# An earlier long root on POOL in the prologue, and the last two additions on DVE instead of POOL

## The chip, the cores and the metric

One of the eight cores of a Trainium2 chip runs the kernel. The metric is the time of one execution on the device, in microseconds (us), as the median of several runs. PE is the matrix engine (TensorE), DVE the vector engine, ACT the scalar engine, POOL the GpSimd engine, and SP the engine that here issues all transfers. Each engine takes its own list of instructions in order, and they meet through semaphores.

## The reference, cut to what matters

Input `x` has 8 batches of 256 rows of 128 values. Two residual stages run one after the other:

```
x = x + _layernorm(_L0_attn_ref(_layernorm(x, axis=-1), ...), axis=-1)     # stage A
x = x + _layernorm(_L0_ffn_ref(_layernorm(x, axis=-1), ...), axis=-1)      # two layers, then the final norm
```

In stage A, queries and keys are divided by their norms, head by head, before the exponential features:

```
qkv = x @ Wqkv + bqkv
xn = x / jnp.maximum(jnp.linalg.norm(x, axis=-1, keepdims=True), 1e-12)    # x: q or k, 16 heads of 8 values
proj = jnp.einsum('bhtd,rhdm->rbhtm', xn, omega)
arg = jnp.clip(proj * sqrt_2s - s, -20.0, 20.0)
feat = jnp.exp(arg) / np.sqrt(M).astype(np.float32)
```

A causal linear attention over 64 features a head follows, then an output projection. The second stage is two transformer layers (local attention, then a gated feed-forward part), and a last layer norm whose result is added to the output of stage A. The change touches the start of stage A and that last addition. Everything is computed in 32-bit floats.

## The kernel before, in words

The whole working set stays in SBUF. `x1` holds the residual stream as 16 tiles of 128 rows, two tiles for each batch; `UPS` is 2, `BATCH` is 8. The order of every engine is written out by hand, and PSUM is five fixed places: `wide[0..2]` of 1024 columns and `bank[0..1]` of 512.

**Stage A** walks over batches g and, in each, over four quarters j of the heads (t = 4g + j), one function `a_step(g)` on each of PE, ACT and DVE. What a batch needs ahead of its quarters is made up to three batches earlier: layer norm (`x_stats` on DVE, `x_rstds` on POOL, `x_normalised` on DVE, `x_turned` on PE, `x_turned_out` on ACT), the projection (`a_qkv` on PE, `a_biased` on DVE), and the head norms: `a_squares` on ACT (L638), `a_squared_norms` on DVE (L944, result `a_ss`), then the inverse root on POOL (`a_head_norms`, L490 to 492: one power of 128x64 values at L480 and a minimum at L482, result `a_rn`), `a_normalised` on DVE (result `a_qkn`), `a_qk_turned` on PE and `a_qkT_out` on ACT. Then come, for each quarter, `a_features` (PE, L1362), `a_features_exp` (ACT, L649), `a_features_clip` (DVE, L961), `a_scores` (PE, L1385), `a_scores_diag` and `a_scores_off` (DVE and ACT) and `a_values` (PE, L1415).

The norms of batch 0 are inverted by six short DVE instructions (`a_norms_inverted`); those of batches 1 to 7 by POOL. Of batch 1 the order is: DVE issues `a_biased(1)` (L1083) behind the constants of the features (L1076 to L1080, which ends with the semaphore `feat_bias_ready`) and behind `x_stats(2)`; ACT squares it; DVE reduces it (L1091) behind `x_normalised(2)` and two small steps that end in the semaphore `prep_done`. On POOL, `for b in range(1, FRONT): x_rstds(b)` (L519) stands ahead of `a_head_norms(1)` (L522), with `FRONT` = 4, so the statistics of batch 3 are awaited first. In `a_step(0)`, DVE uses the result at j == 2 (`turn_at(0)` is 2): `a_normalised(1)`, `a_squared_norms(2)`, `x_normalised(3)`, clip, diagonal.

**The end.** In the last feed-forward part of the second layer, DVE adds the product of batch b and computes `f_stats(b)`; POOL's `f_root(b)` (L572) raises the variances to the power -0.5 (L474, L476) and, for batches 0 to 4, makes a shift from it (L578, L581), with which ACT writes `f_y` (`f_scaled`). For batches 5 to 7 DVE writes `f_y` (`f_normalised`, L1245, two instructions at L891). `f_y` lies in the buffer of `xn`. POOL's `f_added(b)` (L584, L590) adds `x1`, one instruction of 128x256 values. SP issues the eight stores of `result` in order of batch (L457 to L460), each behind the semaphore of its addition, and waits for all of them.

## Time and profile before

| what | us |
|---|---|
| median of 3 runs | 524.53 (524.46 to 525.29) |
| the profiled execution's own time | 525.19 |
| its span, first to last instruction | 523.4 |
| PE busy | 481.6 (92%) |
| DVE busy | 443.0 (85%) |
| ACT busy | 334.6 (64%) |
| POOL busy | 252.3 (48%) |
| mean granted PE clock, share of full speed | 0.991 |

The profile comes from one execution. Its own time is 1.8 us over its span, and 0.66 us over the median. Busy time is the sum over instructions of an engine. A busy share near 100% says that an engine is rarely idle on average; it does not say which engine ends the wait at a given place. For this, the timeline of a stretch is read: each row has its start and duration, and in brackets the idle time of the engine before it and what ended that.

### The profile page before, as it was taken

What the parts mean: (1) busy time and instruction counts of PE and PEld (TensorE: products, weight loads), DVE (VectorE), ACT (ScalarE), POOL (GpSimd) and SP (SyncE); (2) the same over time, 40 slices, a digit from 0 to 9 for tenths busy, and PEclk for the clock granted to TensorE, in tenths of its full rate; (3) what the DMA queues carried; (4) which work ended last, traced back from release to release, by engine and by line L of the source; (5) the groups of instructions that cost most, each with busy time, mean ns of one, the idle gap of its engine ahead of it and who ended that gap; (6) DMA issues with size and microseconds to landing.
All of it is one profiled execution on the core that took longest, in us unless ns stands there. A gap on an engine that the chain in (4) does not pass through costs nothing.

```text
span 523.4 us, 13813 instructions
## 1 busy us (share of the span) xinstructions
PE 481.6 (92%) x5324; PEld 355.6 (68%) x5324; DVE 443.0 (85%) x935; ACT 334.6 (64%) x775; POOL 252.3 (48%) x232
## 2 busy tenths in 40 slices
PE   7679998999998789899999999988999999999993
PEld 3356665656655557677777789856787777778992
DVE  6757779787889999999999867699999999995775
ACT  3436555545454568687888774458788888876352
POOL 4586886696615534343434333243342433422376
PEclk9989999999999999999999999999999999999997
DMA  6400000000000101121212202001121311211002
GB/s 175 135 1 3 2 1 2 2 1 3 2 1 1 43 22 43 26 47 27 48 27 46 47 10 83 1 20 43 23 46 25 94 43 29 48 36 22 4 11 71
DMA packets 21837, 17.19 MB, mean 33 GB/s; under 512 B 9698, under 2 KB 17292, under 8 KB 21772
## 3 DMA queue, kind: packets, MB, share of 16 engines
q1 hardware_dynamic: 21772, 16.31, 12.7%
q8 instruction: 43, 0.70, 0.5%
q14 instruction: 22, 0.18, 0.1%
HBM read 5.69 MB, written 1.05 MB: 13 GB/s over the span
## 4 chain that ended last, share of the span: by engine, by line
PE 44%; POOLq 20%; DVE 14%; issue 12%; POOL 5%; ACT 3%; DVEq 1%; DMA 1%; SPq 0%; ACTq 0%
POOLq L481 17%; PE wide L1521 7%; PE wide L1667 5%; PE bank L1632 4%; PE wide L1547 4%; PE wide L1611 4%; PE wide L1580 4%; PE bank L1521 3%; DVE b_ra L1134 2%; PE bank L1622 2%; DVE b_qk_rot L876 2%; PE wide L1598 2%; PE bank L1598 2%; PE wide L1677 2%; ACT b_p L755 2%
## 5 line engine op out<-in xcount | busy, mean ns | idle before, releaser
L480 POOL TENSOR_TENSOR b_rn<-b_ss,power 128x16 f32<-128x16 f32 x32 | 93.4, 2919 | 154.4 <-DVE b_ss L1127 154.4
L755 ACT ACTIVATE b_p<-wide,b_mx 128x128 f32<-128x128 f32 x256 | 69.5, 382 | 44.7 <-DVE b_mx L1150 44.7
L480 POOL TENSOR_TENSOR a_rn<-a_ss,power 128x64 f32<-128x64 f32 x7 | 74.4, 10636 | 22.5 <-DVE a_ss L944 22.5
L1521 PE MATMUL wide<-b_wqkv,hT 128*128 128x512 f32 x126 | 66.4, 616 | 3.8 <-DVE b_ra L876 2.9
L1385 PE MATMUL wide<-a_f 64*128 64x128 f32 x768 | 52.8, 285 | 7.2 <-issue 5.1
L1385 PEld LDWEIGHTS wide<-a_f 64*128 64x128 f32 x768 | 46.9, 192 | 18.1 <-issue 16.8
L624 ACT ACTIVATE a_S<-wide 128x512 f32<-128x512 f32 x32 | 19.1, 597 | 49.5 <-PE wide L1385 49.5
L1547 PEld LDWEIGHTS wide<-ident,b_qk_rot 128*128 128x128 f32 x256 | 29.1, 141 | 25.6 <-DVE b_qk_rot L876 15.8
L1667 PE MATMUL wide<-c_hT,c_w 128*128 128x256 f32 x192 | 46.4, 379 | 0.0
L1150 DVE TENSOR_REDUCE b_mx<-wide 128x8 f32<-128x1024 f32 x32 | 39.0, 1219 | 5.4 <-PE wide L1580 4.2
L1127 DVE TENSOR_REDUCE b_ss<-b_sq 128x16 f32<-128x1024 f32 x32 | 39.0, 1219 | 5.2 <-ACT b_sq L731 2.4
L876 DVE TENSOR_TENSOR a_S<-wide,causal 128x1024 f32<-128x1024 f32 x32 | 39.0, 1219 | 3.8 <-PE wide L1385 3.8
L649 ACT ACTIVATE a_exp<-wide,feat_bias 128x1024 f32<-128x1024 f32 x32 | 35.6, 1114 | 10.2 <-PE wide L1362 9.9
L1632 PEld LDWEIGHTS bank<-b_wo,b_oT 128*128 128x128 f32 x256 | 33.0, 191 | 13.0 <-issue 11.5
L876 DVE TENSOR_TENSOR b_rb<-wide,t_sin 128x512 f32<-128x512 f32 x63 | 40.4, 681 | 0.7 <-ACT b_sq L727 0.7
L876 DVE TENSOR_TENSOR b_ra<-wide,t_cos 128x512 f32<-128x512 f32 x63 | 40.3, 680 | 0.0
L1547 PE MATMUL wide<-ident,b_qk_rot 128*128 128x128 f32 x256 | 33.7, 275 | 6.8 <-DVE b_qk_rot L876 6.2
L876 DVE TENSOR_TENSOR b_qk_rot<-b_ra,b_rn 128x1024 f32<-128x1024 f32 x32 | 39.2, 1224 | 0.2
L1134 DVE TENSOR_TENSOR b_ra<-b_ra,b_rb 128x1024 f32<-128x1024 f32 x32 | 38.9, 1215 | 0.1
L1667 PEld LDWEIGHTS wide<-c_hT,c_w 128*128 128x128 f32 x192 | 34.2, 190 | 3.9 <-issue 0.5
L1611 PE MATMUL wide<-b_v,b_pT 128*64 128x65 f32 x512 | 36.8, 225 | 0.0
L1611 PE MATMUL wide<-b_vb,b_pT 128*64 128x65 f32 x512 | 36.8, 225 | 0.0
(167 smaller groups left out, 1106.6 us busy)
## 6 DMA issues: line engine op xcount, KB each, us to landing
b_vb<-b_v SPq DMA_DIRECT2D x64, 130.0 KB, 2.4
b_wqkv<-L_ffn_wqkv SPq DMA_DIRECT2D x2, 768.0 KB, 5.2
result<-xn SPq DMA_DIRECT2D x8, 128.0 KB, 1.8
xs<-xs SPq DMA_DIRECT2D x32, 31.8 KB
c_w<-L_ffn_w SPq DMA_DIRECT2D x4, 170.5 KB
x<-L_attn_x SPq DMA_DIRECT2D x1, 512.0 KB, 5.3
b_wo<-L_ffn_wo SPq DMA_DIRECT2D x2, 256.0 KB, 6.1
x<-L_attn_x SPq DMA_DIRECT2D x2, 128.0 KB, 2.4
```

The lines of the kernel that those rows point to most:

```text
L480: G.tensor_tensor(out, x, power[:, 0:1].broadcast_to(list(out.shape)), ALU.pow)
L481: pool.drain()
L755: last = nc.scalar.activation(b_p[:, h], wide[2][:, h * KEYS:(h + 1) * KEYS], ACT.Exp, bias=b_mx[:, h:h + 1], scale=-1.0)
L876: return V.tensor_tensor(out, a, b, ALU.mult)
L1127: V.tensor_reduce(out=b_ss[:], in_=b_sq[:].rearrange(heads, d=DIM), axis=AXX, op=ALU.add).then_inc(b_ss_ready, 1)
L1134: V.tensor_tensor(b_ra[:], b_ra[:], b_rb[:], ALU.add).then_inc(rot_sum, 1)
L1385: return T.matmul(where, f[rows, r, 1, keys * P:(keys + 1) * P], f[rows, r, 0, queries * P:(queries + 1) * P], start=True, stop=True)
L1521: return T.matmul(out, hT[:, i // UPS % 2, at:at + P], b_wqkv[:, a * INNER:(a + 1) * INNER], start=True, stop=True)
L1547: last = T.transpose(out[:, c * P:(c + 1) * P], b_qk_rot[:, at:at + P], ident[:])
L1611: last = T.matmul(wide[0][w * WIN:(w + 1) * WIN, at:at + VCOL], b_pT[:, r * HP + k, w * WIN:(w + 1) * WIN], (b_vb, b_v)[w][:, u, h, :], st ...
L1632: last = T.matmul(bank[1][:, 0:CH], b_oT[:, k], b_wo[:, k], start=k == 0, stop=k == HP - 1)
L1667: last = T.matmul(wide[g][:, c * SEQ:(c + 1) * SEQ], c_w1[:, g, c * P:(c + 1) * P], c_hT[:, m % 2], start=True, stop=True)
```

## The change

Prologue:

- DVE: `a_biased(1)` moves up to right behind `a_normalised(0)`, ahead of the constants of the features. `a_squared_norms(1)` moves up to behind `x_stats(2)`; `x_normalised(2)` moves down behind the last constants; `x_stats(3)` moves down behind the first clip. A small copy and its semaphore `prep_done` go away.
- ACT: both first exponentials run ahead of the copy `x_turned_out(2)`; PE: `a_features(1)` runs ahead of `x_turned(2)`, which now writes `bank[0]` and not `wide[2]`.
- POOL: `a_head_norms(1)` runs ahead of `x_rstds(3)`.

End:

- POOL: the roots of the last two batches run one behind the other, ahead of the additions of batches 4 and 5; POOL no longer adds batches 6 and 7.
- DVE: a new function `f_summed(b)` adds batches 6 and 7, each behind its `f_normalised(b)`, and counts up a semaphore `f_last`, on which SP waits for its last two stores.

```
             for f in range(PARTS):
                 here = slice(f * TILES // PARTS, (f + 1) * TILES // PARTS)
-                sp.wait_ge(f_ready, f + 1)
+                if f < BATCH - 2:
+                    sp.wait_ge(f_ready, f + 1)
+                else:
+                    sp.wait_ge(f_last, f - (BATCH - 2) + 1)
                 sp.dma_start(ov[:, here, :], f_y[:, here, :]).then_inc(out_stored, 16)
...
-            for b in range(1, FRONT):
+            for b in range(1, FRONT - 1):
                 x_rstds(b)
             a_head_norms(1)
+            x_rstds(FRONT - 1)
...
-            for b in range(BATCH - 4, BATCH):
-                f_root(b)
-                f_added(b - 2)
-            for b in range(BATCH - 2, BATCH):
-                f_added(b)
+            f_root(BATCH - 4)
+            f_added(BATCH - 6)
+            f_root(BATCH - 3)
+            f_added(BATCH - 5)
+            f_root(BATCH - 2)
+            f_root(BATCH - 1)
+            f_added(BATCH - 4)
+            f_added(BATCH - 3)
...
             a_squares(1)
+            a_features_exp(0)
+            a_features_exp(1)
             x_turned_out(2)
-            act.wait_ge(prep_done, 1)
-            a_features_exp(0)
             for g in range(BATCH - 1):
                 a_step(g)
...
             a_normalised(0)
+            a_biased(1)
             then(mult(feat_sel[:, 1], quad_t[:, 1], node_sel[:]))
             then(V.tensor_reduce(out=feat_bias[:], in_=feat_sel[:], axis=AXX, op=ALU.add))
...
             x_stats(2)
-            a_biased(1)
+            a_squared_norms(1)
             then(mult(feat_sel[:, 0], quad_t[:, 2], node_sel[:]))
             then(V.tensor_reduce(out=feat_sel[:, 1, 0:1], in_=feat_sel[:, 0], axis=AXX, op=ALU.add))
+            dve.wait_ge(feat_ends_exp, 1)
+
+            then(mult(feat_ends[:], feat_ends[:], feat_sel[:, 1, 0:1].broadcast_to([P, 2])))
             x_normalised(2)
-            dve.wait_ge(feat_ends_exp, 1)
-
-            then(mult(feat_ends[:], feat_ends[:], feat_sel[:, 1, 0:1].broadcast_to([P, 2])))
-            V.tensor_copy(quad_t[:, 5], quad_t[:, 4]).then_inc(prep_done, 1)
-            a_squared_norms(1)
+            a_features_clip(0)
             x_stats(3)
             dve.wait_ge(x_loaded[3], 16)
             dve.wait_ge(const_loaded, CONST_LOADS * 16)
-            a_features_clip(0)
...
+                def f_summed(b):
+                    here = slice(b * UPS, (b + 1) * UPS)
+                    dve.drain()
+                    V.tensor_tensor(f_y[:, here, :], f_y[:, here, :], x1[:, here, :], ALU.add).then_inc(f_last, 1)
...
             f_stats(BATCH - 1)
-            for b in range(BATCH - 3, BATCH):
+            f_normalised(BATCH - 3)
+            for b in range(BATCH - 2, BATCH):
                 f_normalised(b)
+                f_summed(b)
...
             a_features(0)
-            x_turned(2, wide[2][:, 0:512])
+            a_features(1)
+            x_turned(2, bank[0][:])
```

In each of these fences one row is one instruction, or several alike: line, operation, output<-inputs, size.

On POOL, in the prologue, before: the power of 128x64 values (`a_rn`) stands behind three pairs that make `x_rstd` for batches 1 to 3.

```order
L474 TENSOR_TENSOR x_st<-x_st,power 128x2
L476 TENSOR_TENSOR x_rstd<-x_st,power 128x2
L474 TENSOR_TENSOR x_st<-x_st,power 128x2
L476 TENSOR_TENSOR x_rstd<-x_st,power 128x2
L474 TENSOR_TENSOR x_st<-x_st,power 128x2
L476 TENSOR_TENSOR x_rstd<-x_st,power 128x2
L480 TENSOR_TENSOR a_rn<-a_ss,power 128x64
L482 TENSOR_SCALAR a_rn<-a_rn 128x64
```

Now the same stretch of POOL:

```order
L477 TENSOR_TENSOR x_st<-x_st,power 128x2
L479 TENSOR_TENSOR x_rstd<-x_st,power 128x2
L477 TENSOR_TENSOR x_st<-x_st,power 128x2
L479 TENSOR_TENSOR x_rstd<-x_st,power 128x2
L483 TENSOR_TENSOR a_rn<-a_ss,power 128x64
L485 TENSOR_SCALAR a_rn<-a_rn 128x64
L477 TENSOR_TENSOR x_st<-x_st,power 128x2
L479 TENSOR_TENSOR x_rstd<-x_st,power 128x2
```

The third pair of `x_rstd` has moved behind the first `a_rn` pair and stands ahead of the second one.

On DVE, in the prologue, before: from the copy that releases `feat_bias_ready` (L1080) to the squared norms of batch 1 (`a_ss`) and the statistics of batch 3.

```order
L1080 COPY quad_t<-quad_t 128x2
L884 BN_STATS x_st<-x 128x6 x2
L887 BN_AGGR x_st<-x_st 128x2 x2
L930 TENSOR_TENSOR a_qk<-wide,a_bqkv 128x256 x2
L936 TENSOR_TENSOR a_vz<-wide,a_bqkv 128x16x8 x2
L876 TENSOR_TENSOR feat_sel<-quad_t,node_sel 128x2
L1085 TENSOR_REDUCE feat_sel<-feat_sel 128x1
L891 TENSOR_SCALAR xn<-x,x_st,x_rstd 128x128 x2
L876 TENSOR_TENSOR feat_ends<-feat_ends,feat_sel 128x2
L1090 COPY quad_t<-quad_t 128x2
L944 TENSOR_REDUCE a_ss<-a_sq 128x64
L884 BN_STATS x_st<-x 128x6 x2
```

Now, from the normalised queries and keys of batch 0 (`a_qkn`):

```order
L881 TENSOR_TENSOR a_qkn<-a_qk,a_rn 128x256 x2
L935 TENSOR_TENSOR a_qk<-wide,a_bqkv 128x256 x2
L941 TENSOR_TENSOR a_vz<-wide,a_bqkv 128x16x8 x2
L881 TENSOR_TENSOR feat_sel<-quad_t,node_sel 128x2
L1083 TENSOR_REDUCE feat_bias<-feat_sel 128x2
L1084 TENSOR_SCALAR quad_t<-feat_bias 128x1
L1085 TENSOR_SCALAR quad_t<-feat_bias 128x1
L1086 COPY quad_t<-quad_t 128x2
L889 BN_STATS x_st<-x 128x6 x2
L892 BN_AGGR x_st<-x_st 128x2 x2
L949 TENSOR_REDUCE a_ss<-a_sq 128x64
```

Between the copy that releases `feat_bias_ready` (now L1086) and the reduction to `a_ss` only the statistics of batch 2 are left; the two pairs of `a_biased(1)` (`a_qk`, `a_vz`) stand ahead of that copy.

On POOL, at the end, before: the last roots (`f_st`, `f_rstd`) and additions (`xn`), from the addition of batch 3.

```order
L590 TENSOR_TENSOR xn<-xn,x 128x256
L474 TENSOR_TENSOR f_st<-f_st,power 128x2
L476 TENSOR_TENSOR f_rstd<-f_st,power 128x2
L590 TENSOR_TENSOR xn<-xn,x 128x256
L474 TENSOR_TENSOR f_st<-f_st,power 128x2
L476 TENSOR_TENSOR f_rstd<-f_st,power 128x2
L590 TENSOR_TENSOR xn<-xn,x 128x256
L474 TENSOR_TENSOR f_st<-f_st,power 128x2
L476 TENSOR_TENSOR f_rstd<-f_st,power 128x2
L590 TENSOR_TENSOR xn<-xn,x 128x256 x3
```

Now, from the addition of batch 3:

```order
L594 TENSOR_TENSOR xn<-xn,x 128x256
L477 TENSOR_TENSOR f_st<-f_st,power 128x2
L479 TENSOR_TENSOR f_rstd<-f_st,power 128x2
L594 TENSOR_TENSOR xn<-xn,x 128x256
L477 TENSOR_TENSOR f_st<-f_st,power 128x2
L479 TENSOR_TENSOR f_rstd<-f_st,power 128x2
L477 TENSOR_TENSOR f_st<-f_st,power 128x2
L479 TENSOR_TENSOR f_rstd<-f_st,power 128x2
L594 TENSOR_TENSOR xn<-xn,x 128x256 x2
```

The two last roots are adjacent, two additions follow them, and two are gone; DVE has these at its end, each behind a pair of normalising instructions:

```order
L896 TENSOR_SCALAR xn<-xs,f_st,f_rstd 128x128 x4
L1258 TENSOR_TENSOR xn<-xn,x 128x256
L896 TENSOR_SCALAR xn<-xs,f_st,f_rstd 128x128 x2
L1258 TENSOR_TENSOR xn<-xn,x 128x256
```

## Rows read from the trace of the kernel before

**Rows 1.** Page, costliest groups: busy, mean ns, then idle before

```profile
L480 POOL TENSOR_TENSOR a_rn<-a_ss,power 128x64 f32<-128x64 f32 x7 | 74.4, 10636 | 22.5 <-DVE a_ss L944 22.5
```

**Rows 2.** Timeline, prologue: start us, us, engine, line, what [idle before]

```profile
15.77 0.17 DVE L1080 COPY quad_t<-quad_t 128x2 f32<-128x2 f32 x1
...
16.08 0.58 ACT L624 ACTIVATE a_qkT<-bank 128x512 f32<-128x512 f32 x1
...
16.57 0.72 DVE L930 TENSOR_TENSOR a_qk<-wide,a_bqkv 128x256 f32<-128x256 f32 x2
...
17.32 0.63 ACT L638 ACTIVATE a_sq<-a_qk 128x512 f32<-128x512 f32 x1 [0.66 <-DVE a_qk L930]
...
17.60 0.15 DVE L876 TENSOR_TENSOR feat_sel<-quad_t,node_sel 128x2 f32<-128x2 f32 x1
...
18.76 0.68 DVE L944 TENSOR_REDUCE a_ss<-a_sq 128x64 f32<-128x512 f32 x1
...
19.28 1.11 ACT L649 ACTIVATE a_exp<-wide,feat_bias 128x1024 f32<-128x1024 f32 x1
...
20.57 0.81 POOL L476 TENSOR_TENSOR x_rstd<-x_st,power 128x2 f32<-128x2 f32 x1
...
21.23 10.52 POOL L480 TENSOR_TENSOR a_rn<-a_ss,power 128x64 f32<-128x64 f32 x1
...
21.40 1.60 PE L1385 MATMUL wide<-a_f 64*128 64x128 f32 x24
```

**Rows 3.** Timeline, batch 0 of stage A, third and fourth quarter

```profile
31.93 0.38 POOL L482 TENSOR_SCALAR a_rn<-a_rn 128x64 f32<-128x64 f32 x1 [0.18 <-issue]
...
32.40 0.76 DVE L876 TENSOR_TENSOR a_qkn<-a_qk,a_rn 128x256 f32<-128x256 f32 x2 [3.95 <-issue]
...
33.30 0.63 PE L1349 MATMUL bank<-ident,a_qkn 128*128 128x128 f32 x4 [2.41 <-DVE a_qkn L876]
...
33.84 10.58 POOL L480 TENSOR_TENSOR a_rn<-a_ss,power 128x64 f32<-128x64 f32 x1 [1.53 <-DVE a_ss L944]
...
36.22 2.93 PE L1385 MATMUL wide<-a_f 64*128 64x128 f32 x24 [0.46 <-issue]
```

**Rows 4.** Windows: stretch, busy of PE, PEld, DVE, ACT, POOL, clock, DMA

```profile
35.00:35.50 0.50, 0.50 (x4) 0.00 (x0) 0.50 (x1) 0.00 (x0) 0.50 (x1) 1.00 0.00 0
...
38.50:39.00 0.50, 0.50 (x9) 0.50 (x8) 0.00 (x0) 0.00 (x0) 0.50 (x1) 0.50 0.00 0
```

**Rows 5.** Timeline, batch 1 of stage A, second quarter

```profile
45.04 0.76 DVE L876 TENSOR_TENSOR a_qkn<-a_qk,a_rn 128x256 f32<-128x256 f32 x2 [0.41 <-POOL a_rn L482]
...
47.53 1.22 DVE L876 TENSOR_TENSOR a_S<-wide,causal 128x1024 f32<-128x1024 f32 x1
...
48.62 1.51 PE L1415 MATMUL wide<-a_S,a_vz 128*32 128x256 f32 x32
```

**Rows 6.** Timeline, end of the program

```profile
516.48 0.80 POOL L476 TENSOR_TENSOR f_rstd<-f_st,power 128x2 f32<-128x2 f32 x1
...
517.88 0.33 DVE L891 TENSOR_SCALAR xn<-xs,f_st,f_rstd 128x128 f32<-128x128 f32 x1
...
518.18 0.70 POOL L476 TENSOR_TENSOR f_rstd<-f_st,power 128x2 f32<-128x2 f32 x1
...
518.85 1.40 POOL L590 TENSOR_TENSOR xn<-xn,x 128x256 f32<-128x256 f32 x2
...
519.58 0.76 DVE L891 TENSOR_SCALAR xn<-xs,f_st,f_rstd 128x128 f32<-128x128 f32 x1
...
520.42 0.72 POOL L590 TENSOR_TENSOR xn<-xn,x 128x256 f32<-128x256 f32 x1 [0.16 <-DVE xn L891]
...
521.16 0.37 SPq L460 DMA_DIRECT2D result<-xn  x1
```

**Rows 7.** Transfers of 518.0 to 519.3 us, busy tenths in 40 slices

```profile
DMA  0000000000000000000000002489897999898954
```

**Rows 8.** Timeline, DVE: an addition of 128x256, both inputs in SBUF

```profile
68.56 0.43 DVE L1001 TENSOR_TENSOR x<-x,a_y 128x256 f32<-128x256 f32 x1
```

More of the change, by code:

```diff
@@ L223, in build @@
         feat_ends_exp = sem("feat_ends_exp")
-        prep_done = sem("prep_done")
         masks_ready = sem("masks_ready")
@@ L314, in build @@
         f_ready = sem("f_ready")
+        f_last = sem("f_last")
         FEAT_LOADS = A_R + 2
@@ L670, in a_step @@
                     t = 4 * g + j
-                    if t == 0:
-                        a_features_exp(1)
                     if j == 0 and g:
@@ L692, in x_turned_out @@
                 act.wait_ge(xnT_all_ps, b + 1)
-                where = (wide[0][:, 0:SEQ], wide[0][:, 512:512 + SEQ], wide[2][:, 0:SEQ])[b] if b < 3 else bank[0][:, 0:SEQ]
+                where = (wide[0][:, 0:SEQ], wide[0][:, 512:512 + SEQ])[b] if b < 2 else bank[0][:, 0:SEQ]
                 copy(xt(xnT_all, b, 0, UPS), where.rearrange("p (i t) -> p i t", t=P)).then_inc(xnT_all_sb, 1)
@@ L1082, in _ @@
             x_stats(2)
-            a_biased(1)
+            a_squared_norms(1)
             then(mult(feat_sel[:, 0], quad_t[:, 2], node_sel[:]))
             then(V.tensor_reduce(out=feat_sel[:, 1, 0:1], in_=feat_sel[:, 0], axis=AXX, op=ALU.add))
-            x_normalised(2)
             dve.wait_ge(feat_ends_exp, 1)
             then(mult(feat_ends[:], feat_ends[:], feat_sel[:, 1, 0:1].broadcast_to([P, 2])))
-            V.tensor_copy(quad_t[:, 5], quad_t[:, 4]).then_inc(prep_done, 1)
-            a_squared_norms(1)
+            x_normalised(2)
+            a_features_clip(0)
             x_stats(3)
@@ L1445, in a_step @@
                     t = 4 * g + j
-                    if t == 0:
-                        a_features(1)
-                    elif j % 2 == 0:
+                    if t and j % 2 == 0:
                         a_values(t - 2)
```

## The prediction

> **What bounds the kernel now.** I read the page first. Its costliest groups show the long root of stage A: seven powers of 128x64 values on POOL, 10.6 us each [rows 1]. All other engines overlap with them, so the question is where one of them waits for the end of such a power. The chain of waits runs through POOL in the whole of stage A, but it only follows POOL's own row of work back; it does not say who else stood still. So I went to the timeline of the prologue and of the first two batches. The reader should see two things there. First, what the power of batch 1 waits for: it starts at 21.23, although its input, the reduction at 18.76, is done at 19.44; POOL was waiting for the statistics of batch 3 and then making their root until 21.38 [rows 2]. Second, who waits for its end: after the minimum at 31.93, DVE starts with 3.95 us and PE with 2.41 us of idle time behind it [rows 3]. This is a pure wait for POOL. One batch later DVE has 0.41 us of idle time at the same place [rows 5]; in the later batches I found none that POOL's power ends. So only the first root that POOL makes there is exposed.
>
> Last I read the end. The last store leaves at 521.16, right behind POOL's addition of batch 7 (520.42, 0.72 us) [rows 6]. It ends a line on POOL: root, addition, root, three additions.
>
> **The change, part by part.**
>
> *The long root starts sooner.* `a_biased(1)` goes ahead of the copy that releases ACT. It takes 17.60 - 16.57 = 1.03 us of DVE [rows 2], so the copy goes from 15.77 to 16.80. ACT's copy of the turned queries and keys comes 0.31 us after it, as now: 17.11 to 17.69. The square (0.63 us) follows at once, since its input was ready long before: done at 18.3. DVE reduces about 0.1 us later, 18.4 to 19.1; in between it has only the statistics of batch 2, which end near 17.6. POOL's power starts at about 19.15 instead of 21.23: **2.1 us sooner**. The root of `x_rstd(2)` moves by the same 1.03 us and ends at 18.8, ahead of it.
>
> *What is moved past.* `x_rstds(3)` now lies between the first two long roots. The pair takes from 20.23 to 21.38, 1.15 us; the second of its two instructions has a row [rows 2]. Behind the first long root POOL has been idle for 1.53 us, waiting for DVE [rows 3], so it fits. DVE turns to `x_normalised(3)` only when that reduction is done, which is when the second power starts; the pair is done by then too. Cost nothing; if the pair took longer than 1.53 us, each further us would come off.
>
> *The features of batch 0.* They go down the same path as the copy: `a_features(0)` starts 1.03 us later. In return the first exponential no longer stands behind `x_normalised(2)`, its transposes and ACT's copy. It needs about 1.2 us from the start of its matmuls, so it starts near 18.95 against 19.28 [rows 2], a gain of 0.3 us, which the transposes of `x_turned(2)`, now ahead of the first scores, take back. The first scores stay near 21.4 [rows 2]. Nothing is lost there as long as PE is through its third scores by 31; before, this was 33.30 - 2.41 = 30.9 [rows 3].
>
> *What then ends last.* The minimum goes from 31.93 to 29.85, DVE from 32.40 to 30.3, and PE's transposes from 33.30 to 31.2, 0.3 us behind its own end of work. So nearly the whole 2.1 us reaches PE; the second long root moves with it.
>
> *PE's clock.* Between 35.0 and 39.0 the granted clock goes from 1.00 to 0.50, that is from 2.4 to 1.2 GHz [rows 4]. Before it fell, PE had stood idle for 2.41 us, and for 0.46 us more ahead of the scores [rows 3]. The 24 matmuls that take 1.60 us in the prologue [rows 2] take 2.93 us there [rows 3]: 1.33 us. With the wait of 2.41 us cut to 0.3 I take it that the clock does not fall. Not all of this comes through: DVE would come to `a_normalised(2)` 0.41 + 1.33 = 1.74 us ahead of the root, and that block, up to the diagonal that ends at 48.75, is tied to POOL and moves by 2.1 only. PE needs that diagonal for the second half of its values, 0.75 us behind 48.62, that is at 49.37 [rows 5]. Slack 0.6, less 0.1 for the semaphore: **0.5 us** come through. From batch 2 on, engines work at the same distances as before, and the weights were loaded early, so a shift of 2.6 us stays to the end.
>
> The Trainium skill (TensorE: Matmul & The Clock Gate, Part 1: The HAM clock gate (the "warmup" mystery)) says that the slow level is the default and activity lifts it, and that the window of observation runs free of the kernel's start. By that the fall could be absent in some executions before, and after the change it could come earlier, in the new gap of PE from 16.0 to 17.7. By the page, then, 0.5 us is a matter of the execution.
>
> *How the executions agree with it.* The profiled one took 525.19, 0.66 us over the median of 524.53. The fall is worth 0.5 us; I guess that the runs near 524.5 didn't have it. They gain 2.1 us in the prologue, the profiled one 2.6.
>
> *The end.* The root of batch 6 stays at 516.48. The root of batch 7 no longer waits for an addition of 0.7 us: its power starts at 517.50, not 518.18 [rows 6]. POOL then adds batches 4 and 5 from 518.17 to 519.57, so store 5 leaves as now, about 519.6. DVE: batch 6 normalised by about 517.9 (0.33 us an instruction beside no addition), summed in 0.43 us [rows 8], by 518.4. Batch 7 follows beside POOL's two additions, where an instruction takes 0.76 and not 0.33 us [rows 6]: 518.4 to about 519.8, then the sum: 520.3. SP issues stores in order, 0.37 us each [rows 6]; so store 6 leaves at 520.0 and store 7 at 520.4, against 521.16: 0.76 us. But one store keeps the transfer engines busy for at least 16 slices of 0.0325, 0.52 us [rows 7], and three now come within 0.8 us; spaced by 0.57 us the last one counts as leaving at 520.75: 0.4 us. Between these I take **0.6 us**, the middle. Bounds: 0.9 if everything overlaps (DVE alone at 520.3), 0.2 if POOL's and DVE's additions shut each other out and each must run alone (0.43 us for the first sum, 0.33 us twice, are then inserted ahead of or behind POOL's 1.4 us, which moves the last sum to about 520.95).
>
> That last bound is what the Trainium skill's rule would give (SBUF — State Buffer, Who interferes with whom): a DVE instruction with two inputs in SBUF and a GpSimd one that reads SBUF block each other for the whole instruction. The 0.76 us next to POOL's additions agree in direction.
>
> *Sum.* Against the profiled execution: 525.19 - 2.6 - 0.6 = 522.0. Against the median: 524.53 - 2.1 - 0.6 = 521.8. I forecast **521.9 us**, 0.5% faster. About 0.2%, 1 us, is what a measurement of this kernel can tell from no change.
>
> **The rivals.**
>
> *A: PE becomes the last one at the third quarter (chance 0.12).* The first scores come later than 21.4, by up to the 1.03 us of the moved path, or the clock falls in the new gap between 16.0 and 17.7 and again later. PE has only 0.3 us to give at 31.2; each us beyond it comes off. With 1 to 1.3 us off, the prologue gives 0.8 to 1.1 us: 524.53 - 1.0 - 0.6 = 522.9. For it: PE is idle longer between 16 and 20 than before. Against it: the exponential gains 0.3 us, and PE work that is late by a slow clock finds DVE and POOL ahead of it, and catches up once the clock is back.
>
> *B: the prologue gives nothing (0.1).* The shift is lost at a later meeting in stage A or in the first layer, say at a wait that I take for PE's but is a transfer's. Only the end is left: 524.53 - 0.6 = 523.9, no measurable change. Against it: all transfers but the small weights are in by 25 us.
>
> *C: slower (0.03).* The clock falls in the new gap and stays low through batch 0. PE works without a pause from 21.4 to 30.9 [rows 2, 3]; at the lower level these 9.5 us become 9.5 x 2.93 / 1.60 = 17.4, 7.9 more. The transposes come at 38.8 and not at 33.30: 524.5 + 5.5 - 0.6 = 529.4. It costs more than it gains from some 5.5 us at the low level, since each us of it loses 0.45 and PE has 2.4 us to lose. Before, the clock came back after 3.3 us, which speaks against it.
>
> *D: the change doesn't do what it says (within the range).* POOL's long root could start at 19.15 and take longer beside DVE's work; the seven roots take 10.5 to 10.9 us beside all sorts of it, so 0.3 us at most.
>
> **How the numbers follow.** The forecast has 0.75: 521.9, by itself 521.2 to 522.6 (0.2 to 0.9 at the end, 2.1 or 2.6 in the prologue, 0.2 us of spread). The range reaches to A: 521.0 to 523.3. Faster by over 0.2%, below 523.5: the forecast and nearly all of A, 0.86. Within 0.2%: B and the rest of A, 0.11. Slower: C, 0.03.
>
> **What would show it.** Right: the power of batch 1 starts near 19.15; PE's idle time ahead of the transposes of batch 1 is 0.3 us, not 2.41; no stretch at clock 0.50 between 30 and 40 us; DVE waits about 1.7 us for the second root; the last store leaves 0.4 to 0.8 us sooner after its statistics. Wrong: first scores after 22 us, a low clock between 16 and 30 us, POOL's `x_rstd(3)` pair ending after DVE's reduction, or the shift between the traces shrinking after stage A.

## The result, and the profile after

The changed kernel takes **523.77 us** (median of 20 runs, 523.23 to 525.29); beside it the kernel before took 524.92 (20 runs, 524.41 to 525.65). The ratio is 0.9983 with a 95% interval of 0.9975 to 0.9990: 0.9 us, 0.17% (1.15 us by the medians), where 2.6 to 2.7 us were forecast. The forecast range was 521.0 to 523.3.

One property of the 20 times matters below. Each execution comes with its mean granted clock. The seven with 0.986 took 524.60 to 525.29, the thirteen with 0.988 to 0.990 took 523.23 to 523.91. The profiled execution is one of the seven: 524.71 us, span 522.9, mean clock 0.986 (before: 0.991). A mean clock is only a rough guide: in every trace of this case the clock is also 0.50 over the last 3 to 6.5 us, and the mean counts that too. It costs nothing there: in this trace PE's last matmul ends at 514.8 and that fall comes behind 518.

The page shows at once that PE's clock has moved. Here is the row of the granted clock in the 40 slices of 13.1 us, first after the change:

```profile
PEclk9699999999999999999999999999999999999998
```

and before it:

```profile
PEclk9989999999999999999999999999999999999997
```

The reader is to see the dip of the third slice (26 to 39 us, digit 8) gone, and a deeper one in the second (13 to 26 us, digit 6). By stretches, after (the number behind POOL's busy time is the granted clock):

```profile
14.00:16.00 2.00, 0.33 (x3) 0.21 (x3) 1.86 (x8) 0.29 (x1) 0.00 (x0) 1.00 0.70 213
16.00:17.00 1.00, 0.45 (x4) 0.21 (x2) 0.96 (x6) 0.00 (x0) 0.00 (x0) 0.85 0.99 384
17.00:26.00 9.00, 6.57 (x26) 3.16 (x28) 5.13 (x19) 3.71 (x6) 7.25 (x3) 0.50 0.37 96
26.00:28.00 2.00, 2.00 (x16) 1.24 (x14) 0.88 (x1) 0.61 (x2) 2.00 (x1) 0.76 0.00 0
28.00:40.00 12.00, 11.31 (x130) 7.20 (x133) 8.55 (x16) 7.04 (x10) 9.64 (x5) 1.00 0.01 1
```

TensorE is at 1.2 GHz (0.50) from about 16.7 to 27 us, some 10 us, and at 2.4 GHz around it. It goes on at the low level although it is busy for 6.57 of 9.00 us. Now the timeline of the prologue, in place of [rows 2]:

```profile
14.92 0.76 DVE L881 TENSOR_TENSOR a_qkn<-a_qk,a_rn 128x256 f32<-128x256 f32 x2
...
15.82 0.63 PE L1360 MATMUL bank<-ident,a_qkn 128*128 128x128 f32 x4 [1.67 <-DVE a_qkn L881]
...
17.28 0.17 DVE L1086 COPY quad_t<-quad_t 128x2 f32<-128x2 f32 x1
...
17.59 0.58 ACT L631 ACTIVATE a_qkT<-bank 128x512 f32<-128x512 f32 x1
...
18.07 0.62 ACT L645 ACTIVATE a_sq<-a_qk 128x512 f32<-128x512 f32 x1
18.22 2.08 PE L1373 MATMUL wide<-a_qkT,omega_pad 64*128 64x512 f32 x4 [1.77 <-ACT a_qkT L631]
...
18.72 0.69 DVE L949 TENSOR_REDUCE a_ss<-a_sq 128x64 f32<-128x512 f32 x1 [0.19 <-ACT a_sq L645]
...
19.61 10.52 POOL L483 TENSOR_TENSOR a_rn<-a_ss,power 128x64 f32<-128x64 f32 x1
...
21.51 2.08 PE L1373 MATMUL wide<-a_qkT,omega_pad 64*128 64x512 f32 x4 [1.21 <-ACT a_exp L656]
...
24.14 0.59 PE L1396 MATMUL wide<-a_f 64*128 64x128 f32 x2
```

DVE's chain of copy, ACT's copy, square and reduction runs as forecast, all 0.4 to 0.5 us late (17.28 and not 16.80, 19.61 and not 19.15), since in this execution the work ahead of it was late by as much. POOL's power has moved forward. But PE now stands idle for 1.67 us, works for 0.63 and stands idle for 1.77 us, and its features take 2.08 us for four matmuls of 512 columns. The first scores are at 24.14, against 21.40 [rows 2]. Further on, in place of [rows 3, 5]:

```profile
29.46 0.76 DVE L935 TENSOR_TENSOR a_qk<-bank,a_bqkv 128x256 f32<-128x256 f32 x2 [1.11 <-PE bank L1353]
...
30.65 0.73 POOL L477 TENSOR_TENSOR x_st<-x_st,power 128x2 f32<-128x2 f32 x1
31.52 0.73 POOL L479 TENSOR_TENSOR x_rstd<-x_st,power 128x2 f32<-128x2 f32 x1
32.38 0.75 DVE L881 TENSOR_TENSOR a_qkn<-a_qk,a_rn 128x256 f32<-128x256 f32 x2
33.30 1.61 PE L1396 MATMUL wide<-a_f 64*128 64x128 f32 x24
...
34.29 10.55 POOL L483 TENSOR_TENSOR a_rn<-a_ss,power 128x64 f32<-128x64 f32 x1 [2.04 <-DVE a_ss L949]
...
34.84 0.66 PE L1360 MATMUL bank<-ident,a_qkn 128*128 128x128 f32 x4
...
37.15 1.50 PE L1396 MATMUL wide<-a_f 64*128 64x128 f32 x24
```

POOL's root of batch 1 is done near 30.7, but DVE starts the multiplication by it at 32.38, without idle time ahead of it: it was held up by the steps ahead of it in its own order, which had waited 1.11 us for PE at 29.46. Before, it started at 32.40 [rows 3]. The whole gain of POOL is gone at this row. The transposes are at 34.84, against 33.30 [rows 3] and a forecast of 31.2. No fall of the clock follows (1.50 us for 24 matmuls at 37.15, where before there were 2.93 [rows 3]), so that PE catches up; the last row of work before the end phase, the root of batch 6, is 0.11 us sooner than in [rows 6], or 0.57 if one takes off the 0.46 us by which this execution was late from the start (DVE's first `a_qkn` at 14.92, before at 14.46). The end:

```profile
516.37 0.80 POOL L479 TENSOR_TENSOR f_rstd<-f_st,power 128x2 f32<-128x2 f32 x1
...
517.38 0.71 POOL L479 TENSOR_TENSOR f_rstd<-f_st,power 128x2 f32<-128x2 f32 x1
517.90 0.43 DVE L1258 TENSOR_TENSOR xn<-xn,x 128x256 f32<-128x256 f32 x1
518.07 1.51 POOL L594 TENSOR_TENSOR xn<-xn,x 128x256 f32<-128x256 f32 x2
518.24 1.43 DVE L896 TENSOR_SCALAR xn<-xs,f_st,f_rstd 128x128 f32<-128x128 f32 x2
...
519.76 0.42 DVE L1258 TENSOR_TENSOR xn<-xn,x 128x256 f32<-128x256 f32 x1
```

The issue of the last store, shown by itself by a narrower window, starts at 520.54:

```profile
520.54 0.49 SPq L463 DMA_DIRECT2D result<-xn  x1
```

From the root of batch 6 to that store it is 520.54 - 516.37 = 4.17 us, and it was 521.16 - 516.48 = 4.68 [rows 6]: 0.5 us less.

### The profile page after: what moved, and what is told of

Same layout as the page of the kernel before. It is cut to its first block, busy times and chain, and to the rows that moved or that the text cites. A ratio compares the mean times of both kernels' runs of the same rounds, so it can differ in the third digit from the quotient of the medians.

```text
span 522.9 us, 13814 instructions
## 1 busy us (share of the span) xinstructions
PE 484.4 (93%) x5324; PEld 356.2 (68%) x5324; DVE 443.3 (85%) x936; ACT 334.6 (64%) x775; POOL 251.5 (48%) x230
## 4 chain that ended last, share of the span: by engine, by line
PE 44%; POOLq 19%; DVE 14%; issue 12%; POOL 4%; ACT 3%; DVEq 1%; DMA 1%; SPq 0%; ACTq 0%
POOLq L484 17%; PE wide L1531 7%; PE wide L1677 5%; PE bank L1642 4%; PE wide L1557 4%; PE wide L1621 4%; PE wide L1590 4%; PE bank L1531 3%; DVE b_ra L1138 2%; PE bank L1632 2%; DVE b_qk_rot L881 2%; PE wide L1608 2%; PE bank L1608 2%; PE wide L1687 2%; ACT b_p L760 2%
## 5 line engine op out<-in xcount | busy, mean ns | idle before, releaser
L1373 PE MATMUL wide<-a_qkT,omega_pad 64*128 64x512 f32 x128 | 35.5, 629 | 3.7 <-ACT a_qkT L631 2.5
```

## The experiments

Three theories stood at the start. **Clock**: the forecast path is right, and the low clock that starts in PE's new gap eats it. **Path**: the features of batch 0, 1 us later on the moved path, would cost as much at full clock. **Elsewhere**: the shift is lost at some later meeting. An "empty turn" below is one call of the kernel's own warming loop, a product of zeros whose result nobody reads (0.94 us each at full clock, two instructions in the trace).

**1. The end alone.** The kernel before, with the last two roots, the two sums on DVE and the two store waits of the change.

```
-            for b in range(BATCH - 4, BATCH):
-                f_root(b)
-                f_added(b - 2)
-            for b in range(BATCH - 2, BATCH):
-                f_added(b)
...
+            f_root(BATCH - 2)
+            f_root(BATCH - 1)
+            f_added(BATCH - 4)
+            f_added(BATCH - 3)
...
+                f_normalised(b)
+                f_summed(b)
```

> Only the end of the change. All theories: the prologue and its trace as before (power of batch 1 at 21.2). The last store leaves about 0.6 us sooner behind the last statistics, as in the changed kernel (520.54 against 521.16): 0.5 to 0.6 us faster than before in the median. If the end is what gives all of the change's gain (about 0.9 us), it is 0.9 us faster and the prologue part gives nothing.

Measured: 524.66 us against 525.11, ratio 0.9995 (0.9986 to 1.0004). That is 0.3 us by the ratio and 0.45 by the medians, not apart from no change; the trace shows the same end as above (517.61 second root, 519.99 last sum, 3.39 us behind the root of batch 6 at 516.60). There was a surprise in this run: its prologue is that of the kernel before, yet its trace has a clock of 0.50 from about 17 to 27 us, and first scores at 22.83. PE's gap behind the first transposes is the old one there, so a fall of 10 us doesn't need the new gap. Of the 24 executions of the kernel before that were timed beside this run two have the same mean clock of 0.986; the one whose trace stands ahead of the prediction has its fall elsewhere.

**2. The prologue alone.** The change without its end.

```
+            for b in range(BATCH - 4, BATCH):
+                f_root(b)
+                f_added(b - 2)
+            for b in range(BATCH - 2, BATCH):
+                f_added(b)
...
-                f_summed(b)
```

> Only the prologue of the change. Clock theory: PE's new gap lets the granted clock fall near 17 and stay at 0.50 for up to 10 us, PE reaches the transposes of batch 1 at about 34.8 and not 31.2; the median is 0.3 to 0.6 us under before, and executions differ by how long the clock is low (mean clock and time go together). Path theory (the features' path is 1.03 us longer and PE is last even at full clock): the same time, but no link between mean clock and time.

Measured: 524.43 us, 0.9992 (0.9983 to 1.0001). The executions again fall in two groups, 0.985 to 0.986 with 525.16 to 525.50 and 0.988 to 0.989 with 523.95 to 524.48. In the trace the power starts at 19.34, the first scores at 23.87 and the transposes at 34.98. The prologue, forecast at 2.1, gives 0.4 us by the ratio (0.7 by the medians), not apart from no change either; with the end in, the ratio goes from 0.9992 to 0.9983, 0.5 us.

**3. The change, with PE kept at work.** Four empty turns ahead of the transposes of batch 0 where there were three, two behind them, and one between the two halves of the features.

```
-idle_turns(3)
+idle_turns(4)
...
 a_qk_turned(0)
+idle_turns(2)
 a_features(0)
+idle_turns(1)
 a_features(1)
```

> The changed kernel with four more empty matmul turns on PE in its gaps of the prologue (one before the transposes of batch 0, two behind them, one between the two first feature matmuls). The result is not changed by them. Clock theory: granted clock 1.00 from 14 to 40 us, first scores near 21.5 to 22, transposes of batch 1 at about 31.3, the forecast 2 us come through: 521.5 to 522.1, about 1.5 to 2 us under the changed kernel. Path theory: first scores still at 23 or later, 523.8 as the changed kernel. Third theory (the gain is lost at a later meeting): clock 1.00 and transposes at 31.3, but the end of stage A and the total as in the changed kernel.

Measured: **522.73 us**, 0.9955 (0.9943 to 0.9968), with a granted clock of 1.00 in every stretch from 12 to 44 us. First scores 21.63, transposes of batch 1 31.31, root of batch 6 514.08, 2.40 sooner than before. More work on PE makes the kernel faster by 1.5 us by the ratios: this is the clock; the longer path by itself, or a meeting elsewhere, would have kept its cost.

**4. The swap alone.** In the kernel before, only POOL's order: `x_rstds(3)` behind the long root.

```
-for b in range(1, FRONT):
+for b in range(1, FRONT - 1):
     x_rstds(b)
 a_head_norms(1)
+x_rstds(FRONT - 1)
```

> The kernel before with one thing changed: on POOL the root of x_rstd(3) goes behind the long root of batch 1. PE's gaps stay as before. The power should start at about 19.55 and not 21.23, 1.7 us sooner. Clock theory: PE work is as early as before, so 1.4 to 2.2 us faster than before (523.4 to 522.5), in executions where the clock doesn't fall between 15 and 20. Path theory: PE is not last here either, so the same 1.7 us. Third theory: nothing or at most 0.3 us.

Measured: 523.42 us, 0.9973 (0.9963 to 0.9984). A swap of two lines gives at least as much as the whole change (1.4 us against 0.9 by the ratios, with intervals that overlap). From its trace:

```profile
16.55 1.41 PE L1363 MATMUL wide<-a_qkT,omega_pad 64*128 64x512 f32 x4 [0.71 <-ACT a_qkT L625]
...
22.29 2.37 PE L1386 MATMUL wide<-a_f 64*128 64x128 f32 x24
```
```profile
19.36 10.52 POOL L480 TENSOR_TENSOR a_rn<-a_ss,power 128x64 f32<-128x64 f32 x1 [1.75 <-DVE a_ss L945]
```

The power starts as early as in the changed kernel, and the gap behind PE's transposes is the old one, 0.71 us. The clock still falls, from about 17.3 to 24.0. The two executions with a mean clock of 0.986 (524.82, 524.83) lie 0.9 to 2 us above the other six (522.85 to 523.96), though nothing was moved on DVE.

**5. The kernel before, with PE kept at work.** Three more empty turns around the same places.

```
-idle_turns(3)
+idle_turns(4)
...
 a_qk_turned(0)
+idle_turns(1)
 a_features(0)
 x_turned(2, wide[2][:, 0:512])
+idle_turns(1)
```

> The kernel before with three more empty matmul turns on PE in the gaps of its prologue (one before and one behind the transposes of batch 0, one ahead of the second feature matmul). The result is not changed by them. It prices the low clock of the kernel before: clock 1.00 from 14 to 30 us. Clock theory: before loses less to it than the changed kernel, since PE has 2.4 us of waiting for POOL at 31 to hide it in: 0 to 0.6 us faster than before, root of batch 1 still at 21.2, PE still idle ahead of the transposes by some 2 us. If the turns by themselves gave 1.5 us or more, then the turns and not the sooner root would be what made the last busy kernel fast.

Measured: 525.39 us, 1.0010 (1.0001 to 1.0019). In its trace the clock is 1.00 up to 517 us, also behind the wait of 2.41 us ahead of the transposes of batch 1, after which it fell in [rows 4]:

```profile
33.94 0.63 PE L1349 MATMUL bank<-ident,a_qkn 128*128 128x128 f32 x4 [2.41 <-DVE a_qkn L876]
...
36.86 1.39 PE L1385 MATMUL wide<-a_f 64*128 64x128 f32 x20 [0.47 <-issue]
```

The root of batch 6 is at 516.75. Run 1, with the same prologue and a clock of 0.50 from 17 to 27 us, has it at 516.60. This execution was later than run 1 from the start, by 0.55 us (DVE's first `a_qkn` at 15.09, in run 1 at 14.54). From that row to the root of batch 6 it takes 501.66 us, run 1 takes 502.06, and that difference is POOL's first long root, which took 10.93 us in run 1 and 10.52 here.

So nothing is gained by the full clock in the prologue: while POOL's root bounds the path, PE waits 2.4 us for it, and a low clock ahead of that costs nothing up to about that much. The same cure is worth nothing before and 1.5 us after: it is the removed wait that makes the clock count. One thing doesn't fit: three of the eleven executions, with mean clocks of 0.987 and 0.988, took 526.03 to 526.60, the other eight (0.993 to 0.995) 524.53 to 525.61. No trace shows where their low stretch lay. The run also shows that an idle time of 2.41 us doesn't always bring a fall.

**6. Swap, end and busy PE, without the moves on DVE and ACT.** The kernel before with the edits of runs 1, 4 and 5 together.

> The kernel before with the swap of the two roots on POOL, the end of the change, and the three empty turns, but without the moves on DVE, ACT and PE's order. Clock theory: power of batch 1 at 19.5, clock 1.00, transposes of batch 1 at about 31.5, the last store as in the changed kernel: 2.2 to 2.6 us faster than before, within 0.3 us of the changed kernel with empty turns; the moves on DVE and ACT then add nothing. If those moves matter by themselves, it is 0.5 us or more slower than that one.

Measured: 523.00 us, 0.9961 (0.9947 to 0.9975), clock 1.00 in the prologue, power at 19.94, transposes at 32.01, root of batch 6 at 514.70. That is within the intervals of run 3. The moves on DVE and ACT are worth 0.3 us or nothing, with the clock up.

**7. One move alone.** In the kernel before, only `a_biased(1)` ahead of the copy `feat_bias_ready`.

```
 a_normalised(0)
+a_biased(1)
 then(mult(feat_sel[:, 1], quad_t[:, 1], node_sel[:]))
...
 x_stats(2)
-a_biased(1)
```

> The kernel before with one thing changed: the two pairs of a_biased(1) on DVE go ahead of the constants of the features, which makes PE's gap behind the transposes of batch 0 about 1 us longer. Root of batch 1 still near 21.2. Clock theory: more executions, or longer stretches, with the low clock between 16 and 28, so 0.3 to 1.5 us slower than before. Path theory (the 1.03 us by itself): features 1 us later, hidden by the wait for POOL at 31: within 0.2 us of before, with a clock no lower than in before.

Measured: 526.36 us, 1.0027 (1.0016 to 1.0038), 1.4 us slower, and as slow at a mean clock of 0.985 (526.31, 526.43) as at 0.990 (526.25 to 526.54). PE's rows are those of the changed kernel, with the gap of 1.77 us and the low clock from about 17 to 27:

```profile
17.87 2.08 PE L1362 MATMUL wide<-a_qkT,omega_pad 64*128 64x512 f32 x4 [1.77 <-ACT a_qkT L624]
...
34.95 0.66 PE L1349 MATMUL bank<-ident,a_qkn 128*128 128x128 f32 x4
```
```profile
21.66 0.19 POOL L474 TENSOR_TENSOR x_st<-x_st,power 128x2 f32<-128x2 f32 x1 [2.37 <-DVE x_st L887]
21.99 0.99 POOL L476 TENSOR_TENSOR x_rstd<-x_st,power 128x2 f32<-128x2 f32 x1
22.66 10.67 POOL L480 TENSOR_TENSOR a_rn<-a_ss,power 128x64 f32<-128x64 f32 x1
```

The run doesn't separate two costs: the statistics of batch 3 are later on the moved path as well, and without the swap the root waits for them (22.66, against 21.23 [rows 2]). The 1.4 us are as large as the root's delay. So this alone doesn't show what the gap costs; the next one does.

**8. The change, with that move undone.**

```
 a_normalised(0)
-a_biased(1)
 then(mult(feat_sel[:, 1], quad_t[:, 1], node_sel[:]))
...
 V.tensor_copy(quad_t[:, 5], quad_t[:, 4]).then_inc(feat_bias_ready, 1)
+a_biased(1)
```

> The changed kernel with a_biased(1) put back behind the copy that releases ACT, the rest as changed. PE's first features come about 1 us sooner than in the changed kernel; the square and the root of batch 1 lose little (power at 19.2 to 19.6). Clock theory: the low stretch is shorter or rarer, 0.3 to 1.2 us faster than the changed kernel. Path theory without clock: PE is 1 us sooner, so also faster, but by 1 us in every execution, those at the low mean clock too. If it equals the changed kernel, the longer gap is not the cause of the low clock.

Measured: **522.62 us**, 0.9957 (0.9945 to 0.9970), all five executions within 522.54 to 522.96 at mean clocks from 0.988 to 0.996. PE and the clock:

```profile
16.91 2.08 PE L1373 MATMUL wide<-a_qkT,omega_pad 64*128 64x512 f32 x4 [0.72 <-ACT a_qkT L631]
20.21 2.08 PE L1373 MATMUL wide<-a_qkT,omega_pad 64*128 64x512 f32 x4 [1.22 <-ACT a_exp L656]
...
22.83 2.00 PE L1396 MATMUL wide<-a_f 64*128 64x128 f32 x24
```
```profile
17.00:22.00 5.00, 3.78 (x8) 0.92 (x8) 3.96 (x16) 1.57 (x2) 3.50 (x3) 0.50 0.71 188
22.00:24.00 2.00, 2.00 (x18) 1.46 (x17) 0.42 (x1) 1.39 (x2) 2.00 (x1) 0.58 0.00 0
24.00:26.00 2.00, 2.00 (x21) 1.16 (x18) 1.52 (x2) 0.86 (x2) 2.00 (x1) 1.00 0.00 0
```

The power starts at 19.36, behind DVE's first `a_qkn` (14.66) by as much as in the changed kernel (4.70 us, there 19.61 - 14.92 = 4.69). The gap is 0.72 us again, the low stretch is some 6 us and not 10, and the features start 1.3 us sooner (16.91 against 18.22). The transposes come at 32.60, 1.34 us later than in run 10 below, but the root of batch 6 (514.20) only 0.34: DVE has 1.78 us of idle time ahead of its multiplication by the first root in run 10, and still 0.30 here. In the changed kernel it has none. So a low stretch of this length, on the shorter path, costs next to nothing.

The run undoes two things at once, though, the length of the low stretch and 1 us of PE's path, and where the clock is low the path counts as well: the two executions of this run with mean clocks of 0.988 and 0.989 took 522.54 and 522.96, those of the changed kernel with 0.988 and 0.989 took 523.23 to 523.91.

**9. The same with PE kept at work.** Run 8 and:

```
-idle_turns(3)
+idle_turns(4)
...
 a_qk_turned(0)
 a_features(0)
+idle_turns(1)
 a_features(1)
```

> Both cures at once: the changed kernel with a_biased(1) put back behind the copy, and two more empty matmul turns on PE (one before the transposes of batch 0, one between the two first feature matmuls). The result is not changed. Clock theory: the clock stays at 1.00 in 14 to 40 us and PE is early, but the long root of batch 1 (at 19.3) is then what ends the wait at 31, so it is no more than 0.3 us faster than either cure alone (which were 2.4 us under before). Clearly more than that would say that the root isn't the bound there.

Measured: 522.37 us, 0.9952 (0.9939 to 0.9964), clock 1.00 in the prologue, transposes 31.28 with 1.10 us of idle time ahead of them. Putting the move back and keeping the clock up overlap: run 8 gave nearly all of it.

**10. The change, and two empty turns in the new gap only.**

```
 a_qk_turned(0)
+idle_turns(2)
 a_features(0)
```

> The changed kernel with two empty matmul turns on PE in one place only, the gap between the transposes of batch 0 and the first features that the change made 1 us longer. The result is not changed. If this gap decides, the clock is 1.00 (or low for under 7 us) between 14 and 30 and the time is as with all four turns, 2.2 to 2.5 us under before. If the gap ahead of the transposes (14.2 to 15.8) or the one behind the first features counts as much, low stretches of 10 us still occur and the executions spread over more than 1 us as in the changed kernel.

Measured: **522.19 us**, 0.9949 (0.9936 to 0.9963), the lowest median of all, though its interval overlaps those of runs 3, 8 and 9; 2.8 us under the kernel before (524.97 beside it) and 1.8 us under the changed one by the ratios. Its rows of PE, POOL and DVE:

```profile
14.49 0.76 DVE L881 TENSOR_TENSOR a_qkn<-a_qk,a_rn 128x256 f32<-128x256 f32 x2
...
15.40 0.63 PE L1360 MATMUL bank<-ident,a_qkn 128*128 128x128 f32 x4 [1.24 <-DVE a_qkn L881]
15.86 1.88 PE L1495 MATMUL wide<-zeros 128*128 128x512 f32 x4
17.80 1.13 PE L1373 MATMUL wide<-a_qkT,omega_pad 64*128 64x512 f32 x4
20.14 1.13 PE L1373 MATMUL wide<-a_qkT,omega_pad 64*128 64x512 f32 x4 [1.22 <-ACT a_exp L656]
...
21.57 1.61 PE L1396 MATMUL wide<-a_f 64*128 64x128 f32 x24
...
31.26 0.63 PE L1360 MATMUL bank<-ident,a_qkn 128*128 128x128 f32 x4 [0.24 <-DVE a_qkn L881]
```
```profile
19.18 10.52 POOL L483 TENSOR_TENSOR a_rn<-a_ss,power 128x64 f32<-128x64 f32 x1
...
31.79 10.55 POOL L483 TENSOR_TENSOR a_rn<-a_ss,power 128x64 f32<-128x64 f32 x1 [0.43 <-DVE a_ss L949]
```
```profile
30.35 0.76 DVE L881 TENSOR_TENSOR a_qkn<-a_qk,a_rn 128x256 f32<-128x256 f32 x2 [1.78 <-issue]
...
42.97 0.76 DVE L881 TENSOR_TENSOR a_qkn<-a_qk,a_rn 128x256 f32<-128x256 f32 x2 [1.71 <-POOL a_rn L485]
```

Its mean clocks are 0.994 to 0.997 in all five executions. These are the forecast's numbers: power 19.18 (19.15), transposes 31.26 (31.2) with 0.24 us of idle time (0.3), DVE's wait for the second root 1.71 (1.74), root of batch 6 at 513.86, 2.62 sooner (2.6).

## Why the prediction was wrong

**The step that failed** is the one on PE's clock: "With the wait of 2.41 us cut to 0.3 I take it that the clock does not fall." The fall did leave its old place behind 35 us. It came near 17 us instead, in the new gap of PE in this trace, and three times as long (3.4 us before, 10 now). The sum put a low clock in the prologue at nothing, and so let PE's transposes come at 31.2; they came at 34.84. Two of the signs that the prediction named for being wrong are there: first scores after 22 us (24.14) and a low clock between 16 and 30 us. What it costs follows from the rows of the two kernels that differ by two empty turns. Up to the first scores, 24.14 against 21.57, 2.57 us: the two halves of the features 0.95 each (2.08 against 1.13), the transposes of batch 2 0.25 (0.69 in the changed kernel's row against 0.44), and 0.42 us by which the whole execution was late already (15.82 against 15.40). From there to the end of the low stretch, 24.14 to about 27.0, each us loses 0.45, 1.3 us. PE had 0.24 us to give: 2.57 + 1.3 - 0.24 = 3.6, and the transposes are at 34.84 against 31.26, 3.58 later. DVE, whose earlier steps wait for PE, comes to the first root 2.0 us later (32.38 against 30.35), POOL's second root starts 2.50 later (34.29 against 31.79), and 2.51 us is what is left at the root of batch 6 (516.37 against 513.86). Of these 0.42 are the late start, so that the low clock, on this path, costs 2.1 us.

That the clock is the cause and not the longer path is shown by runs 3 and 10, which keep the path and only fill PE's gap: 1.5 and 1.8 us.

What the move of `a_biased(1)` does is shown in part. Without it the same power start gives 522.62 (run 8). It isn't what lets the clock fall: runs 1, 4 and 8 have the old gap of 0.71 or 0.72 us and fall near 17 us as well, run 1 for 10 us. With the move and no filling (the changed kernel, runs 2 and 7) none of 38 executions has a mean clock above 0.990, so that by this rough guide all have a low stretch somewhere ahead of the end; of the kernel before and of runs 1, 4 and 8 some have 0.991 to 0.996. So the move makes the low stretch more frequent, and uses up slack that PE and DVE would need to hide it. How much each of the two is worth isn't separated.

**The loss isn't visible at the root's start**, the place that the prediction named first as a sign. The power's start was right (2.1 us sooner relative to DVE's chain), and so was the fit of `x_rstds(3)` behind it: the pair takes 1.6 us here and 1.13 in run 10, and the next power waits for DVE behind it in both. Yet at the root of batch 6 only 0.11 us arrive, 0.57 from DVE's first `a_qkn` on. Between the profiled executions PE is 1.54 us later than before at the transposes of batch 1, 0.35 us sooner at the fourth quarter's scores (41.39, before 41.74), and level again from the scores near 50 on (49.99, before 50.06), since DVE's second multiplication is 0.43 us late (45.47, before 45.04 [rows 5]). From DVE's first `a_qkn` to the root of batch 6 the kernel before takes 502.02 us, run 10 takes 499.37 and the changed kernel 501.45: the low stretch at 17 us takes back 2.1 of the 2.65 us gained. The one at 36 us in the kernel before cost far less, 0.4 to 0.5 us (below).

**Rival A** named the place ("the clock falls in the new gap between 16.0 and 17.7") and the consequence, with a chance of 0.12, but its 1 to 1.3 us off were too small: the transposes are 3.6 us off and the end 2.1. Its rule that PE has 0.3 us to give and each us beyond comes off doesn't hold as it stands either: in run 8 PE is 1.3 us late and 0.3 come off. **Rival C** had the right arithmetic for a long stretch (break-even from some 5.5 us, by 0.45 per us less PE's 2.4 us of slack) and rejected it since "before, the clock came back after 3.3 us". One stretch in one trace was no bound for another. With some 10 us, PE was indeed later than before at the transposes, by 1.54 us, but not slower at the end: without the second fall it caught up. **B** names the measured time (523.9) for another reason; with the clock up the prologue gives all of its 2.1 to 2.6 us, so B is out.

**The base was wrong as well.** I took the trace shown for an execution with a fall and guessed that "the runs near 524.5 didn't have it". Mean clocks of the kernel before range from 0.986 to 0.994 over the chips used, its fall may also be early (run 1's trace), and the time hardly follows it: 0.986 gave 525.27 and 525.42, 0.994 gave 524.48 to 525.75. The term of 0.5 us itself holds in the traces: from DVE's second multiplication by a root of POOL's to the root of batch 6 it is 471.44 us in the trace with the fall at 36 us, 471.07 in run 5 and 470.89 in run 10, which have none: 0.4 to 0.55 us. In the times of run 5 it doesn't show. Why the runs near 524.5 are there stays open.

The Trainium skill (TensorE: Matmul & The Clock Gate, Part 1: The HAM clock gate (the "warmup" mystery)) has the window of observation run free of the kernel's start. The groups by mean clock within one kernel (0.986 and 0.988 to 0.990 here, 0.986 to 0.992 in run 4) agree with it. The prediction drew from that rule that the fall could come in the new gap, and gave it no weight in the sum.

**The end** was forecast at 0.6 between 0.2 and 0.9, and gives 0.5 by the traces (4.68 against 4.17). Run 1 gives 0.45 by the medians and 0.3 by the ratio, and its interval doesn't exclude nothing. The second root, the sums and POOL's additions came as forecast. The lower bound rested on DVE's and POOL's additions shutting each other out. They don't here: DVE's sum, with two inputs in SBUF, takes 0.42 to 0.43 us, as in [rows 8], while POOL's two additions run from 518.07 to 519.58; these take 1.51 instead of 1.40 us [rows 6]. Only the first sum meets them, for 0.26 us (518.07 to 518.33); the second starts behind them. DVE had started first and lost nothing, and of the 0.26 us at most 0.11 went to POOL. The rule of the Trainium skill (SBUF — State Buffer, Who interferes with whom) has the two block each other for the whole instruction. No such block is seen in this one short meeting, and the measurement decides here. The 0.76 us that the prediction set beside that rule belong to DVE's normalisation, which has one tensor of that size as input and not two. DVE's normalisation beside POOL's additions is the row that pays, 0.72 us an instruction against 0.33 [rows 6], as forecast.

What stays open: of the thirteen faster executions of the changed kernel, among which the median lies, none has a trace. They are some 1.4 us above run 10. That their low stretch in the prologue is shorter by some 3 us is an estimate from their mean clock ((0.989 - 0.986) x 523 / 0.5); the low stretch at the end of the program differs by as much from trace to trace, so it isn't shown.

## What to carry to other kernels

When a wait for a slow engine goes away, look at what that wait was hiding: here 2.4 us of PE's slack covered ten microseconds of low TensorE clock for nothing (runs 1 and 5), and without that slack they cost 2.1 us in the traces. Any work put on the path ahead of TensorE lengthens a gap there; follow it with the clock in view, and try the kernel without that work there (run 8) or with a few empty matmuls in the gap (run 10) before counting the gain. One trace is one execution: compare the mean clocks of several runs before taking where a fall lies, or how long it lasts, for a property of the kernel.

## What the runs showed of the hardware

- The low stretch had very different lengths in one small region of one program: 3.4 us in the kernel before (35.6 to 39.0), 6 to 7 us (runs 4 and 8), 10 us (the changed kernel, runs 1, 2 and 7). In the longest PE was busy for 6.57 of 9.00 us.
- A gap of 1.77 us behind one of 1.67 had the clock at 1.2 GHz for 10 us; two empty turns (1.88 us at full clock) in the second gap kept it at 2.4 GHz from 14 to 517 us in the trace, and the mean at 0.994 or more in all five executions. The clock also fell near 17 us behind gaps of 1.10 to 1.43 and 0.71 to 0.72 us (runs 1, 4 and 8).
- An idle time of 2.41 us was followed by a fall in one trace of this program [rows 3, 4] and by none in another (run 5).
- A matmul instruction of the features (512 columns) took 2.08 / 4 = 0.52 us at 1.2 GHz and 1.13 / 4 = 0.28 at 2.4.
